# Projections and search counts in 64-row tiles, around the last pair of scores of a period

## The chip, the cores and the metric

The kernel runs on one core of one Trainium2 chip. The metric is the device time of one execution in microseconds (us), the median of several runs.

## What is computed

The input is `x` of 16 batches with 512 tokens of 256 values. Each token is normalised (`xn`), and then

```python
out = x + attention(xn) + ffn(xn)
# attention: q = rms_norm(xn @ Wq.T), k = rms_norm(xn @ Wk.T), v = xn @ Wv.T, 16 heads of 16 values,
#            softmax(q k / 4) v, then @ Wo.T
# ffn: scores = layer_norm(xn) @ centroids.T; for each of 8 experts in turn the 1024 tokens
#      with its highest scores that are not yet taken; routed + w2(gelu(w1(layer_norm(routed))))
```

All values are float32. The kernel multiplies projections as three products of a high and a low part of each factor (`PRODUCTS`).

## The kernel before, in words

The program of each of the five engines is written out by hand, and semaphores order them. There are two stages one after the other: attention with the routing of the tokens (`attention_and_routing`), then the experts (`experts`), which the change leaves as they are.

**Periods.** Attention goes through 128 periods, 8 for each batch `b` (`PERIODS`); `at` is the number of a period and `kk = at % 8` its place in the batch. A period makes four blocks of scores, `heads(e, b, 4 * kk)` to `heads(e, b, 4 * kk + 3)` (L481 to L494). A block is two matmuls at once, one on SBUF rows 0 to 63 and one on rows 64 to 127, each 512 columns wide, into the two banks of `S[n % 2]`. ScalarE takes the exponential of each block (`softmax`, L704 to L708) into `prob`. There are two `S` buffers, so a block waits until the exponential of the block two before it has ended (`s_exp`). Two `weigh` calls per period (L496 to L508) multiply the exponentials of the period before with `v` into `pv`, in four tiles of 32 output rows.

On TensorE a period is written as: block 0, block 1, two `weigh`, block 2, block 3, one projection, the work on `x` of a later batch, one search matmul. The last ten periods (`lean`) have another order.

**Projections.** In each period up to batch 14 there is one: of q or k for half of the heads (`project_qk`, L437: six matmuls 512 columns wide into `W[0]` or `W[1]`), of v (`project_v`, L456) or of the output (`project_o`, L466), these two with twelve matmuls of 256 columns. `qk_at` and `v_at` give the period. `W` has two buffers of one PSUM bank each and the projections alternate between them. One period later VectorE transposes a q or k result (`turn_raw`, L837) or copies a v result (`copy_v`, L861); ScalarE copies an output result (`evict_o`, L694).

**Work on x.** In periods 0 to 31 a later batch is prepared: VectorE takes moments and normalises (`norm_x`, L784), TensorE transposes (`turn_x`, L412) and computes routing scores (`score_x`, L424), VectorE keeps them (`keep_score`, L822). They share the PSUM bank `R`. `turn_x` of half 0 waits for `s_sT`, the first step of `keep_score`.

**Search.** From period 32 on (`ROUTE`) the tokens of one expert are found in 12 periods (`ROUNDS`); `routed(at)` gives expert `ex` and round `i`. In rounds 0 to 10 VectorE counts for seven candidate bounds (`ask`: `ge`, L942, then `part_cnt`, L945), TensorE sums over partitions with a matmul of 7 columns against ones (L539, in `route_tensor`), and in the next period VectorE reads the sum (`answer`, L950). Round 11 (`choose`) has three small matmuls (L542 to L544). In round 0 of the next expert VectorE first works on ties (`choose_ties`, L963 to L974), and in round 1 it places the tokens found (`place`, L976). TensorE waits at the search matmul for `r_pc`, `r_ch` or `r_last`.

## Time and profile before

| | |
|---|---|
| three runs | 1067.08, 1067.27, 1067.78 us |
| median | 1067.27 us |
| span of the profiled execution, first to last instruction | 1066.4 us |
| what a run has around a span | 0.7 to 1.4 us |
| busy share of the span: PE, DVE, ACT, POOL | 96%, 76%, 70%, 67% |

The profile names PE for matmuls of TensorE, PEld for its weight loads, which can run beside matmuls, DVE for VectorE, ACT for ScalarE and POOL for GpSimd. The span is the yardstick of a sum over instructions; the time of a run is the span and what lies around it. Ends of matmuls are modelled, their starts are recorded. A release in brackets tells how long the engine had been idle and whose work ended that.

### The profile page before, as it was taken

How to read it: one execution, taken by the hardware profiler on the slowest of the kernel's cores; microseconds unless marked ns; L12 is line 12 of the kernel's file. 1: busy time of each engine (PE TensorE's matmuls, PEld its weight loads, DVE VectorE, ACT ScalarE, POOL GpSimd, SP SyncE). 2: the span in 40 equal slices, each digit the busy share in tenths (PEclk: the TensorE clock that was granted, in tenths of full speed). 3: DMA queues.
4: the chain of work that ended last, by engine and by line, in shares of the span. 5: the costliest groups of instructions: out<-in, count | busy, mean ns of one | idle time of the engine just before them, and what ended most of it. 6: DMA issues, size and time to landing. Idle time of an engine off the chain costs nothing.

```text
span 1066.4 us, 20796 instructions
## 1 busy us (share of the span) xinstructions
PE 1028.9 (96%) x7222; PEld 671.1 (63%) x7222; DVE 810.5 (76%) x1893; ACT 745.4 (70%) x966; POOL 716.1 (67%) x753
## 2 busy tenths in 40 slices
PE   4889999999999999999999988999999999999997
PEld 4445555544554455454545433598889999988897
DVE  8999897787777777777867777696877777687861
ACT  3678888888888888888888876764655455465550
POOL 5677878677767777677677755667656676766434
PEclk9999999999999999999999999999999999999999
DMA  4644744453543533534444355143524344442313
GB/s 152 202 150 139 255 158 143 156 167 115 181 148 116 204 127 129 189 121 160 156 154 168 115 190 182 49 136 61 129 45 124 85 90 95 84 129 50 65 21 40
DMA packets 83530, 138.15 MB, mean 130 GB/s; under 512 B 9936, under 2 KB 35792, under 8 KB 83408
## 3 DMA queue, kind: packets, MB, share of 16 engines
q1 hardware_dynamic: 54560, 103.05, 28.1%
q0 software_dynamic: 12288, 16.79, 9.2%
q10 hardware_dynamic: 16560, 16.78, 4.8%
q8 instruction: 66, 1.08, 0.4%
q14 instruction: 56, 0.46, 0.1%
HBM read 86.25 MB, written 50.33 MB: 128 GB/s over the span
## 4 chain that ended last, share of the span: by engine, by line
PE 88%; DVE 7%; issue 2%; POOL 1%; ACT 1%; POOLq 0%; ACTq 0%; DVEq 0%
PE pv L507 19%; PE W L1487 17%; PE S L1473 17%; PE S L492 14%; PE W L451 9%; PE W L476 5%; PE W L462 4%; DVE xb L787 2%; ACT prob L708 1%; PE R L421 1%; PE R L1459 1%; PE pv L1459 1%; DVE xb L1031 1%; PE R L432 0%; DVE raw L842 0%
## 5 line engine op out<-in xcount | busy, mean ns | idle before, releaser
L708 ACT ACTIVATE prob<-S 128x1024 f32<-128x1024 f32 x512 | 496.5, 1025 | 96.5 <-PE S L492 95.7
L507 PE MATMUL pv<-prob,v 128*17 128x512 f32 x2048 | 247.6, 597 | 0.5 <-DVE oT L875 0.5
L492 PE MATMUL S<-stq,stk 64*128 64x512 f32 x1024 | 194.4, 452 | 6.0 <-ACT prob L708 4.4
L492 PEld LDWEIGHTS S<-stq,stk 64*128 64x128 f32 x1024 | 84.4, 184 | 129.7 <-ACT prob L708 111.2
L1750 POOL DMA_INDIRECT out<-prob,order_rows x64 | 106.4, 1662 | 53.0 <-DVE prob L1689 42.0
L507 PEld LDWEIGHTS pv<-prob,v 128*17 128x17 f32 x2048 | 46.0, 96 | 112.6 <-issue 111.8
L1549 ACT ACTIVATE wq_act<-S,b 128x512 f32<-128x512 f32 x64 | 43.9, 688 | 94.1 <-PE S L1473 90.3
L1212 POOL TENSOR_TENSOR sq<-raw 128x512 f32<-128x512 f32 x62 | 64.7, 1044 | 62.0 <-DVE raw L842 36.8
L1473 PE MATMUL S<-raw_nT,xT_w 128*128 128x512 f32 x384 | 91.1, 395 | 0.0
L1242 POOL TENSOR_TENSOR lo<-full,hi 128x512 fp32r<-128x512 f32 x62 | 80.2, 1293 | 5.0
L1473 PEld LDWEIGHTS S<-raw_nT,xT_w 128*128 128x128 f32 x384 | 71.6, 188 | 17.7 <-issue 1.7
L1473 PE MATMUL S<-hi,xT_w 128*128 128x512 f32 x256 | 81.7, 395 | 0.0
L1218 POOL TENSOR_TENSOR raw<-raw,rs 128x512 f32<-128x512 f32 x31 | 33.5, 1079 | 55.9 <-ACT rs L692 55.9
L875 DVE STREAM_TRANSPOSE oT<-pv 128x512 f32<-128x512 f32 x64 | 45.4, 710 | 26.2 <-PE pv L507 21.6
L1765 POOL TENSOR_TENSOR e_va<-e_mv,eps_ln 128x4 f32<-128x4 f32 x16 | 8.2, 515 | 74.3 <-DVE e_mv L1607 74.3
L950 DVE TENSOR_SCALAR_CACHE_REDUCE gem<-R 128x7 f32<-128x7 f32 x77 | 12.5, 162 | 59.9 <-PE R L539 59.4
L787 DVE TENSOR_SCALAR xb<-xb,mv,rstd 128x256 f32<-128x256 f32 x64 | 56.2, 937 | 0.8 <-POOL rstd L1188 0.8
L1549 ACT ACTIVATE wk_act<-S,b 128x512 f32<-128x512 f32 x64 | 43.8, 686 | 16.7 <-PE S L1473 15.8
L942 DVE SCALAR_TENSOR_TENSOR ge<-R,cand 128x448 bf16<-128x448 f32 x77 | 53.1, 690 | 2.8
L1473 PEld LDWEIGHTS S<-hi,xT_w 128*128 128x128 f32 x256 | 48.1, 188 | 11.2
L1487 PE MATMUL W<-xh,prob_hid 128*128 128x256 f32 x256 | 51.7, 285 | 0.0
L1487 PE MATMUL W<-xh,stk 128*128 128x256 f32 x256 | 51.6, 285 | 0.0
(257 smaller groups left out, 2582.1 us busy)
## 6 DMA issues: line engine op xcount, KB each, us to landing
stk<-parts SPq DMA_DIRECT2D x93, 256.0 KB, 3.5
stq<-parts SPq DMA_DIRECT2D x93, 256.0 KB, 4.3
xT<-in_w SPq DMA_DIRECT2D x32, 512.0 KB
parts<-hi SPq DMA_DIRECT2D x63, 256.0 KB, 2.1
parts<-lo SPq DMA_DIRECT2D x63, 256.0 KB, 2.1
out<-ao ACTq DMA_DIRECT2D x32, 256.0 KB, 3.6
xb<-in_x ACTq DMA_DIRECT2D x13, 512.0 KB, 4.1
xb<-in_x SPq DMA_DIRECT2D x2, 512.0 KB, 4.9
```

The source lines that it names most:

```text
L451: ins = e.matmul(W[i % 2][:, :], w[n][pw][:, d, u * P:(u + 1) * P], (xh, xl)[px][nb % 2][:, d, :], start=(j == 0), stop=(j == 5))
L476: ins = e.matmul(W[i][:, c * D:(c + 1) * D], (onh, onl)[px][:, u, at:at + P], w["o"][pw][:, u, :], start=(j == 0), stop=(j == 5))
L492: ins = e.matmul(S[n % 2][:, h, :], stack["k"][u][64 * h:64 * h + 64, p, c * P:(c + 1) * P], stack["q"][u][64 * h:64 * h + 64, p, :], star ...
L507: ins = e.matmul(pv[32 * j:32 * j + VW, :], v[b % 2][:, c, 8 * u + 4 * g + j, :], prob[(2 * t + j // 2) % RING][:, j % 2, :], start=(c == ...
L708: e.activation(prob[n % RING][:, :, :], S[n % 2][:, :, :], ACT.Exp).then_inc(s_exp, 1)
L787: ins = e.tensor_scalar(xb[m % XB][:, c, :], xb[m % XB][:, c, :], mv[m % 2][:, c, 0:1], rstd[m % 2][:, c:c + 1], ALU.subtract, ALU.mult)
L1212: e.tensor_tensor(sq[:, n, :], raw[u][:, n, :], raw[u][:, n, :], ALU.mult).then_inc(s_sq, 1)
L1242: e.tensor_tensor(lo[:, i, :], full[:, i, :], hi[:, i, :].bitcast(F32), ALU.subtract).then_inc(s_lo, 1)
L1473: ins = e.matmul(up[fc % UP], w1[pw][d][:, fc // 4, fc % 4 * P:(fc % 4 + 1) * P], nT[n % 2][px][:, d, :], start=(i == 0), stop=(i == 5))
L1487: ins = e.matmul(down[c % 2][:, 0:D], hid[n % 2][ph][fc][:, c * P:(c + 1) * P], w2[pw][fc // 4][:, fc % 4 * D:(fc % 4 + 1) * D], start=(fc ...
L1549: e.activation(act[fc % UP], up[fc % UP], ACT.Gelu_apprx_tanh, bias=b1[:, n // U, fc:fc + 1]).then_inc(f_act, 1)
L1750: e.indirect_dma_start(out=out, out_offset=bass.IndirectOffsetOnAxis(ap=order[:, CH * n + c:CH * n + c + 1], axis=0), in_=y[u][:, c, :], i ...
```

## The change

- One tensor `Wb` holds both banks of `W`; `crossed` is the first 256 columns of each. From period 1 on, except in the lean periods, a projection goes into `crossed`.
- `row_tiles` makes a projection of pairs of matmuls of 256 columns, one on rows 0 to 63 and one on rows 64 to 127, that write to different banks. In its first run (`turn` 0) the upper rows write bank 0 and the lower rows bank 1, in its second they change places. A run is 12 matmuls; there are 24 per projection.
- `start_projection` stands before block 3 and `end_projection` behind it.
- Both halves of `crossed` are written by each projection, so `start_projection` waits (`wait_drained`) until the projection before it has been read.
- `route_tensor` is cut into two halves of 64 rows. Half 0 stands between block 2 and `start_projection`, and has the wait for the search; half 1 stands behind `end_projection`. The work on x comes last in a period.
- VectorE does `turn_raw` or `copy_v` as the first thing of a period, ahead of the search.

```diff
-    W = [ps(f"W{i}", [P, N]) for i in range(2)]
+    Wb = ps("W", [P, 2, N])
+    W = [Wb[:, i, :] for i in range(2)]
+    crossed = Wb[:, :, 0:D]
...
+    def row_tiles(e, operands, n, i, turn):
+
+        for j in range(6):
+            for h in range(2):
+                c = h ^ turn
+                ins = e.matmul(crossed[:, c, :], *operands(n, i, j, c, slice(64 * h, 64 * h + 64)),
+                               start=(j == 0 and turn == 0), stop=(j == 5 and turn == 1))
+        return ins
...
+    def start_projection(e, at):
+
+        kind, n, i = projected(at)
+        wait_drained(e, *projected_before(at))
+        if kind == "o":
+            e.wait_ge(s_onl, 2 * n + 2)
+            row_tiles(e, o_operands, n, i, 0).then_inc(s_straight, 1)
+        else:
+            e.wait_ge(s_xl, 2 * n + 2)
+            row_tiles(e, qk_operands if kind == "qk" else v_operands, n, i, 0).then_inc(s_straight, 1)
+
+    def end_projection(e, at):
+
+        kind, n, i = projected(at)
+        e.wait_ge(s_straight, straight_by(at))
...
-    def route_tensor(e, ex, i):
+    def route_tensor(e, ex, i, h):
+
+        def half(to, weights, moving, first):
+            r = slice(64 * h, 64 * h + 64)
+            return e.matmul(to, weights[r, :], moving[r, :], start=(h == 0 and first), stop=(h == 1),
+                            skip_group_check=True)
+
+        if h == 0:
+            if ex == E - 1:
+                e.wait_ge(r_last, 1)
+            elif i < STEPS:
+                e.wait_ge(r_pc, STEPS * ex + i + 1)
+            else:
+                e.wait_ge(r_ch, 3 * ex + 3)
...
                 if not lean:
                     heads(e, b, 4 * kk + 2)
+                ex, i = routed(at)
+                asked = ex is not None and (ex < E - 1 or i == 0)
+                if asked:
+                    route_tensor(e, ex, i, 0)
+                if projected(at) and not lean:
+                    start_projection(e, at)
                 heads(e, b, 4 * kk + 3)
...
+                if projected(at) and not lean:
+                    end_projection(e, at)
+                elif projected(at):
                     project_o(e, b - 1, kk - 4)
+                if asked:
+                    route_tensor(e, ex, i, 1)
```

In the order below, `pv` is a weigh, `S` a block of scores, `W` a projection, `R` the search. TensorE before, a period with a projection of q in the search, from block 2 to the next weigh:

```order
L492 MATMUL S<-stq,stk 128x512 [waits s_exp]
L492 MATMUL S<-stq,stk 128x512
L451 MATMUL W<-xh,wq 128x512 [waits s_raw,s_xl]
L451 MATMUL W<-xl,wq 128x512
L451 MATMUL W<-xh,wq 128x512 x2
L451 MATMUL W<-xl,wq 128x512
L451 MATMUL W<-xh,wq 128x512
L539 MATMUL R<-part_cnt,ones_h 128x7 [waits r_pc]
L492 MATMUL S<-stq,stk 128x512 [waits s_exp]
```

The same place after the change:

```order
L574 MATMUL S<-stq,stk 128x512 [waits s_exp]
L574 MATMUL S<-stq,stk 128x512
L612 MATMUL R<-part_cnt,ones_h 128x7 [waits r_pc]
L527 MATMUL W<-xh,wq 128x256 [waits s_xl,s_raw]
L527 MATMUL W<-xh,wq 128x256
L527 MATMUL W<-xl,wq 128x256 x2
L527 MATMUL W<-xh,wq 128x256 x4
L527 MATMUL W<-xl,wq 128x256 x2
L527 MATMUL W<-xh,wq 128x256 x2
L574 MATMUL S<-stq,stk 128x512 [waits s_exp]
L574 MATMUL S<-stq,stk 128x512
L527 MATMUL W<-xh,wq 128x256 [waits s_straight]
```

The first half of the search and twelve matmuls of the projection now stand between block 2 and block 3, and the wait for the search stands ahead of both.

VectorE before, round 0 of the search for a new expert, with the read of a projection behind the search:

```order
L965 TENSOR_SCALAR need<-R 128x1 [waits r_tie]
L966 SCALAR_TENSOR_TENSOR csum<-R,zero 128x64
L968 TENSOR_TENSOR R<-R,csum 128x64 [waits r_place]
L970 SCALAR_TENSOR_TENSOR R<-R,need,eq 128x64 [waits r_place]
L972 TENSOR_TENSOR sel<-gt,R 128x64 [waits r_place]
L974 TENSOR_TENSOR R<-R,sel 128x64 [waits r_sel]
L930 SCALAR_TENSOR_TENSOR R<-R,scores 128x64 [waits r_sel,r_split]
L931 MEMSET R 128x1
L942 SCALAR_TENSOR_TENSOR ge<-R,cand 128x448 [waits r_key]
L945 TENSOR_REDUCE part_cnt<-ge 128x7 [waits r_ge]
L866 COPY v<-W 128x32x16 [waits s_pv,s_vp]
```

After the change:

```order
L968 COPY v<-W 128x32x16 [waits s_pv,s_vp]
L1066 TENSOR_SCALAR need<-R 128x1 [waits r_tie]
L1067 SCALAR_TENSOR_TENSOR csum<-R,zero 128x64
...
L1043 SCALAR_TENSOR_TENSOR ge<-R,cand 128x448 [waits r_key]
L1046 TENSOR_REDUCE part_cnt<-ge 128x7 [waits r_ge]
```

The copy of v moved from behind `part_cnt`, for which TensorE waits, to the head of the period.

## Rows read from the trace of the kernel before

**Rows 1.** The page: busy time, share of the span and instructions; then the granted clock.
```profile
PE 1028.9 (96%) x7222; PEld 671.1 (63%) x7222; DVE 810.5 (76%) x1893; ACT 745.4 (70%) x966; POOL 716.1 (67%) x753
...
PEclk9999999999999999999999999999999999999999
```
**Rows 2.** Stages: start:end, length, busy PE, PEld, DVE, ACT, POOL, clock, DMA share, GB/s.
```profile
38.00:209.00 171.00, 167.06 (x1348) 87.24 (x1348) 149.62 (x347) 142.11 (x176) 137.86 (x142) 1.00 0.50 170
209.00:619.00 410.00, 409.10 (x2922) 203.88 (x2920) 311.01 (x779) 348.23 (x402) 296.14 (x310) 1.00 0.43 151
```
**Rows 3.** Waits from 209 to 619 us: who waited for whom, in total, times, longest.
```profile
PEld S L492 <- ACT prob L708: 72.3, 85, 0.9
ACT prob L708 <- PE S L492: 60.4, 129, 1.1
DVE gem L950 <- PE R L539: 59.4, 58, 1.3
```
**Rows 4.** Timeline of ACT, 303.5 to 309.3: start, us, engine, line, what [idle before <-releaser].
```profile
304.31 1.94 ACT L708 ACTIVATE prob<-S 128x1024 f32<-128x1024 f32 x2 [0.59 <-PE S L492]
306.59 1.94 ACT L708 ACTIVATE prob<-S 128x1024 f32<-128x1024 f32 x2 [0.34 <-PE S L492]
309.12 1.03 ACT L708 ACTIVATE prob<-S 128x1024 f32<-128x1024 f32 x1 [0.59 <-PE S L492]
```
**Rows 5.** Timeline of the weight loads (PEld), the same stretch.
```profile
303.77 0.30 PEld L492 LDWEIGHTS S<-stq,stk 64*128 64x128 f32 x4 [0.85 <-ACT prob L708]
304.43 0.30 PEld L462 LDWEIGHTS W<-wv,xh 128*128 128x128 f32 x2 [0.37 <-issue]
...
306.05 0.44 PEld L492 LDWEIGHTS S<-stq,stk 64*128 64x128 f32 x4
306.73 0.13 PEld L507 LDWEIGHTS pv<-prob,v 128*17 128x17 f32 x8 [0.24 <-issue]
...
308.57 0.30 PEld L492 LDWEIGHTS S<-stq,stk 64*128 64x128 f32 x4 [0.85 <-ACT prob L708]
```
**Rows 6.** Timeline of the matmuls (PE), the same stretch.
```profile
304.78 0.28 PE L462 MATMUL W<-wv,xl 128*128 128x256 f32 x1
...
305.82 0.28 PE L462 MATMUL W<-wv,xl 128*128 128x256 f32 x1
305.94 0.18 PE L539 MATMUL R<-part_cnt,ones_h 128*128 128x7 bf16 x1
```
**Rows 7.** Timeline of PE, 318.8 to 320.5: a projection of q behind block 3.
```profile
318.86 0.50 PE L451 MATMUL W<-xh,wq 128*128 128x512 f32 x1
319.20 0.39 PE L451 MATMUL W<-xl,wq 128*128 128x512 f32 x1
319.43 0.62 PE L451 MATMUL W<-xh,wq 128*128 128x512 f32 x2
319.88 0.39 PE L451 MATMUL W<-xl,wq 128*128 128x512 f32 x1
```
**Rows 8.** Timeline of PE, 267.1 to 267.6: the three small matmuls of round 11.
```profile
267.39 0.18 PE L542 MATMUL R<-gt_cnt,ones_h 128*128 128x1 bf16 x1
267.43 0.19 PE L543 MATMUL R<-eq,below 128*128 128x64 bf16 x1
267.45 0.19 PE L544 MATMUL R<-eq,ones_h 128*128 128x64 bf16 x1
```
**Rows 9.** Timeline of DVE, 303.5 to 309.3: an ordinary round of the search.
```profile
306.17 0.17 DVE L950 TENSOR_SCALAR_CACHE_REDUCE gem<-R 128x7 f32<-128x7 f32 x1 [1.02 <-PE R L539]
...
307.30 0.62 DVE L945 TENSOR_REDUCE part_cnt<-ge 128x7 bf16<-128x448 bf16 x1
307.84 0.68 DVE L866 COPY v<-W 128x512 f32<-128x512 f32 x1
```
**Rows 10.** Timeline of DVE, 267.5 to 276: rounds 0 and 1 of expert 1.
```profile
267.68 0.16 DVE L965 TENSOR_SCALAR need<-R 128x1 f32<-128x1 f32 x1 [2.05 <-PE R L544]
...
270.65 0.62 DVE L945 TENSOR_REDUCE part_cnt<-ge 128x7 bf16<-128x448 bf16 x1
...
272.70 0.23 DVE L983 TENSOR_TENSOR_SCAN csum<-R,zero 128x64 f32<-128x64 f32 x1
...
274.76 0.62 DVE L945 TENSOR_REDUCE part_cnt<-ge 128x7 bf16<-128x448 bf16 x1
```
**Rows 11.** Timelines of DVE and of PEld, 326.9 to 329: round 0 of expert 2.
```profile
328.06 0.62 DVE L945 TENSOR_REDUCE part_cnt<-ge 128x7 bf16<-128x448 bf16 x1
...
327.85 0.30 PEld L492 LDWEIGHTS S<-stq,stk 64*128 64x128 f32 x4 [0.85 <-ACT prob L708]
```
**Rows 12.** Timelines of DVE and PEld, 211 to 218: the first round of the search.
```profile
213.29 0.62 DVE L945 TENSOR_REDUCE part_cnt<-ge 128x7 bf16<-128x448 bf16 x1
...
211.22 0.30 PEld L492 LDWEIGHTS S<-stq,stk 64*128 64x128 f32 x4 [0.85 <-ACT prob L708]
...
213.96 0.10 PEld L539 LDWEIGHTS R<-part_cnt,ones_h 128*128 128x128 bf16 x1 [0.85 <-DVE part_cnt L945]
...
217.12 0.30 PEld L492 LDWEIGHTS S<-stq,stk 64*128 64x128 f32 x4 [0.85 <-ACT prob L708]
```
**Rows 13.** Timeline, 99.3 to 101: a period with kk = 3 ahead of the search.
```profile
100.12 0.63 PE L421 MATMUL R<-ident,xb 128*128 128x128 f32 x4 [0.25 <-DVE sT L826]
```

More of the change, by code:

```diff
@@ L117, in v_at, with is_lean, set_up, projected @@
     return PERIODS * (nb - 1) + 2 + i
+def is_lean(at):
+    return at >= PERIODS * (B - 1) - 2
+def set_up(nb, i):
+    return nb == 0 or (nb == 1 and i < 2)
+def projected(at):
+    b, kk = divmod(at, PERIODS)
+    for m in (b + 1, b + 2):
+        for i in range(4):
+            if m < B and qk_at(m, i) == at and not set_up(m, i):
+                return "qk", m, i
+    for i in range(2):
+        if b + 1 < B and v_at(b + 1, i) == at:
+            return "v", b + 1, i
+    return ("o", b - 1, kk - 4) if b and kk in (4, 5) else None
+def projected_before(at):
+    return next((projected(t) for t in reversed(range(at)) if projected(t)), ("qk", 1, 1))
+def straight_by(at):
+    return sum(1 for t in range(at + 1) if projected(t) and not is_lean(t))
 def squares_at(nb, u):
@@ L524, in shift_tensor @@
         e.wait_ge(g_in, 64 * (n + 1))
[L526 to L533 removed]
+    def route_tensor(e, ex, i, h):
[8 more added lines that the diff above has]
+                e.wait_ge(r_pc, STEPS * ex + i + 1)
+            else:
+                e.wait_ge(r_ch, 3 * ex + 3)
+        if i == 0 and ex:
+            half(R[:, NT:2 * NT], below, sel, True)
+            ins = half(R[:, 2 * NT:3 * NT], ones_h, sel, False)
+            if h:
+                ins.then_inc(r_rank, 1)
@@ L534, in route_tensor @@
         if ex == E - 1:
-            e.matmul(R[:, 3 * NT:4 * NT], below[:, :], sel_last[:, :], start=True, stop=True)
-            e.matmul(R[:, 4 * NT:5 * NT], ones_h[:, :], sel_last[:, :], start=True, stop=True).then_inc(r_rank, 1)
+            half(R[:, 3 * NT:4 * NT], below, sel_last, False)
+            ins = half(R[:, 4 * NT:5 * NT], ones_h, sel_last, False)
+            if h:
+                ins.then_inc(r_rank, 1)
         elif i < STEPS:
-            e.wait_ge(r_pc, STEPS * ex + i + 1)
@@ L539, in route_tensor @@
-            e.matmul(R[:, 0:CAND], ones_h[:, :], part_cnt[:, :], start=True, stop=True).then_inc(r_cnt, 1)
-        else:
-            e.wait_ge(r_ch, 3 * ex + 3)
-            e.matmul(R[:, 0:1], ones_h[:, :], gt_cnt[:, :], start=True, stop=True)
-            e.matmul(R[:, NT:2 * NT], below[:, :], eq[:, :], start=True, stop=True)
-            e.matmul(R[:, 2 * NT:3 * NT], ones_h[:, :], eq[:, :], start=True, stop=True).then_inc(r_tie, 1)
+            ins = half(R[:, 0:CAND], ones_h, part_cnt, not (i == 0 and ex))
@@ L546, in order_tensor @@
+            if h:
+                ins.then_inc(r_cnt, 1)
+        else:
+            half(R[:, 0:1], ones_h, gt_cnt, True)
+            half(R[:, NT:2 * NT], below, eq, False)
+            ins = half(R[:, 2 * NT:3 * NT], ones_h, eq, False)
+            if h:
+                ins.then_inc(r_tie, 1)
     def order_tensor(e, i):
@@ L629, in tensor_program @@
                     turn_x(e, scored(at - 2), 1)
-                ex, i = routed(at)
-                if ex is not None and (ex < E - 1 or i == 0):
-                    route_tensor(e, ex, i)
         weigh(e, 16 * B - 2)
@@ L1104, in vector_program @@
                         shift_vector(e, 2 * b + kk // 4)
+                for m in (nb, nb + 1):
+                    for i in range(4):
+                        if m < B and qk_at(m, i) + 1 == at:
+                            turn_raw(e, m, i)
+                for i in range(2):
+                    if nb < B and v_at(nb, i) + 1 == at:
+                        copy_v(e, nb, i)
                 ex, i = routed(at)
@@ L1138, in vector_program @@
                         sum_squares(e, nb, u)
-                for i in range(2):
-                    if nb < B and v_at(nb, i) + 1 == at:
-                        copy_v(e, nb, i)
                 if b and kk == 1:
```

61 lines of the change are left out of this document (32 added, 29 removed).

## The prediction

> **What bounds the kernel now.** I read the page first: PE is busy for 96% of the span at a granted clock of 1.00 throughout [rows 1], so TensorE looks like the bound. The table of stages splits attention into 38 to 209 us with work on x, and 209 to 619 us with the search [rows 2]. PE is busy there for 409.1 of 410.0 us, but that includes time in which a matmul waits for its weights. The waits say more: block loads waited 72.3 us for exponentials and exponentials 60.4 us for blocks [rows 3]. The two engines wait for each other.
>
> One period in the timelines shows the chain. Block 2 starts its loads at 303.77 [rows 5], ScalarE starts on it at 304.31, and its exponential and that of block 3 end 1.94 later, at 306.25 [rows 4]. Block 1 of the next period needs the buffer of block 3. Four loads begin at 306.05 and take 0.44 instead of the 0.30 at 303.77 [rows 5]; a load is 0.19 long, so the second pair starts at 306.30, 0.05 behind the exponential. The weigh loads follow at 306.73 and the next block 2 at 308.57 [rows 5]. So 0.54 + 1.94 + 0.05 + 0.43 + 1.84 = 4.80 us, which is the period, 308.57 - 303.77. **The projection is not on this chain.** It stands between block 3 and block 0, beside the exponentials. TensorE's own work is as long to within some 0.02 us, which is why PE reads as full. Shorter work off the chain is then worth nothing, and anything that makes block 3 late makes every period longer.
>
> How late may block 3 be? The second exponential starts at 306.25 - 1.02 = 305.23, or 1.46 behind the loads of block 2. An exponential starts 0.54 behind exposed loads, of which 0.11 is the load, so 0.43 behind a matmul whose weights are there. Block 3 may start at 1.46 - 0.43 = 1.03 us.
>
> **The change part by part.** Times here are us behind the loads of block 2.
>
> Switches. The projection and the search before cost a change from 64 to 128 rows and back: 0.11 from the search matmul to the next loads (305.94 to 306.05) [rows 5, 6] and 0.11 for the load, each time. The change takes both away in the search stage, some 0.43 us of TensorE per period. It saves nothing on the chain, whose own two changes (to weigh and back) stay. In the periods up to 31 with a transpose of x, that transpose has 128 rows and stands where the search stood: as many changes as before, no gain.
>
> Row-tile pairs. Twelve projection matmuls of 256 columns step by 0.116 (304.78 to 305.82, nine steps) [rows 6]. A block's pair costs what one matmul of 512 columns costs: block 2 to the projection's load is 0.66 for two pairs [rows 5], and a single matmul with an exposed load is followed after 0.34 [rows 7]. So I price a pair of 256 columns as one such matmul, 0.116; bounds are 0.11, the exposed time of one load, and 0.22, if the two loads of a pair, of 128 columns each, come one behind the other. I take 0.116, since loads of a block's pair begin together [rows 5]. One run is six pairs: 0.70. A projection is 1.39, as before.
>
> Block 3, without a search. Behind block 2 the next matmul can start at 0.34 [rows 7], so block 3 stands at 0.34 + 0.70 = 1.04. That is 0.01 later than it may be: nothing.
>
> Block 3, with half 0 of the search. A 7-column matmul is short (0.03 from one to the next [rows 8]), but the projection's first weights on the same rows can only load when it has begun: 0.11 exposed. No row shows this step; bounds are 0.03, if that load needs no time of its own, and 0.22, if the rows first have to empty. I take 0.11. Block 3 stands at 1.15, the second exponential at 1.58, and the period is 4.92 instead of 4.81: 0.11 more. TensorE's own sum is then some 4.7, so ScalarE's chain decides. Of the 84 search periods (32 to 115) 67 are ordinary: 67 x 0.113 = 7.6 us. Bounds 0 and 15.
>
> Round 11 has three small matmuls in each half, 0.07 more, less 0.05 by which three matmuls at the end already lengthen the period today: 7 x 0.13 = 0.9.
>
> Waits of the search. In an ordinary round VectorE now reads the projection first. The last pair ends at 1.15 + 0.32 + 0.58 + 0.28 = 2.33 (block 3 with the self-wait below, five steps, the last matmul); read 0.68, answer and ask 1.75 (306.17 to 307.92) [rows 9]: `part_cnt` is there at 4.8, ahead of the next block 2 at 4.92. In round 0 it is not. Expert 1's `part_cnt` ends at 271.27, expert 2's at 328.68 where block 2 loads at 327.85, so 0.83 behind [rows 10, 11]. That hurts nobody today, because the wait stands 2.2 behind block 2. Now the read comes first (0.68, less 0.14 since TensorE is done sooner than with the search at its end), so `part_cnt` ends at about 1.37. Then come three small matmuls, a load (0.18) and the run (0.70): block 3 at 2.33, and the exponential 1.30 late instead of 0.04. For experts 1 to 6: 6 x 1.25 = 7.5 us. Round 1 places tokens first: from 272.70 to 275.38 is 2.68 [rows 10]. The last pair of round 0 ends at 2.33 + 0.32 + 0.58 + 0.28 = 3.51; with a read (kk = 1, experts 2, 4 and 6) `part_cnt` comes at 6.9, while the next block 2 loads at 2.76 + 1.02 + 0.05 + 0.43 + 1.84 = 6.1. Block 3 is then 0.7 late three times: 2.1 us. With kk = 5 there is no read and it comes at 0.14, in time. The first round of all ended at 213.91, 2.69 behind block 2 at 211.22, and TensorE waited 0.85 for it [rows 12]. With the read (0.6) ahead it comes at 3.3; the exponential then starts at 4.6, and the period is 8.0 instead of 5.9 (to 217.12): 2.1 us. If VectorE's order should relieve it somewhere, these three sum to 6; if it slides, to 16. What is queued behind the wait are the run, block 3 and through it ScalarE.
>
> The drain. `start_projection` waits for the last projection's read. VectorE reads it at the head of the period, from 2.3 to 3.0, and the next run starts at 4.92 + 0.4: two us of room. `evict_o` on ScalarE begins when that is free, some 2.5, in its gap of 0.34 and 0.59 [rows 4]. Both cost nothing while VectorE isn't behind.
>
> Self-wait. `end_projection` waits for the end of the first run, whose last matmul is 0.28 long and starts 0.12 ahead of block 3. So its first load can't go ahead during block 3: 0.09. In the search stage TensorE has that time. In the 27 periods with a transpose of x TensorE is the bound: 27 x 0.09 = 2.4.
>
> Work on x. With kk = 3 `copy_v` (0.68) now goes ahead of `norm_x` and `keep_score`, for which `turn_x` waits even today [rows 13]. Three periods, 0.65 each: 2.0. The other periods have the transpose of q or k ahead of it already.
>
> **Sum:** 7.6 + 0.9 + 7.5 + 2.1 + 2.1 + 2.4 + 2.0 = 24.6 on a span of 1066.4, so 1091.0; the median of the runs is 0.9 above the span: **1092 us**.
>
> The Trainium skill, "TensorEngine Tiling (Array Packing)", Key Properties, says that changing the tiling mode drains TensorE; the trace agrees with 0.11 per change. By that rule alone the change would be a gain, which is the first rival. "TensorE: Matmul & The Clock Gate", LDWEIGHTS, says that a load takes as long for 32 rows as for 128, since columns count; by it twice as many loads would be twice the load time, unless those of two row groups run together. The trace only shows that they begin together.
>
> **The rivals.**
>
> *TensorE's own work decides, and the switches pay (faster).* For it: 96% busy, and its own sum equals the period. Against it: in the search stage block 1's loads come 0.05 behind an exponential [rows 4, 5]. It decides only if that load had come no sooner without the wait. Saved 0.43 less 0.11 for half 0, over 85 periods: 27 us, so 1040; with the waits of rounds 0 and 1 some 1050.
>
> *Half 0 is free.* If its load and the first one of the run go beside the end of block 2, and pairs step by 0.11, the ordinary term and that of round 11 go: 1067.3 + 16 = 1083.
>
> *Pairs don't run side by side.* At 0.22 a pair, block 3 is 0.64 later in 85 periods (54 us), and the 27 PE-bound periods lose 1.3 each (35): 1180.
>
> *No difference.* Half 0 free and the search's results early enough, because VectorE has 1.02 us of idle time per round [rows 9]: 1067 to 1069. Against it: round 0 needs 3.2 us of VectorE in a row behind the read [rows 10].
>
> **How the numbers follow.** The forecast has 0.60, half 0 free 0.20, pairs in sequence 0.07, the switches pay 0.08, no difference 0.05. About 0.2%, or 2 us, can be told from no change here. The first three are slower by more than that: 0.87. Range: the bounds of the forecast (ordinary 0 to 15, waits 6 to 16, the rest 3 to 7) give 1076 to 1106; with half 0 free and other such waits in it, and 0.2 left out, 1070 to 1114.
>
> **What would show it.** Right: ordinary search periods of 4.9 us in which the load of block 1 still comes 0.05 behind an exponential; PE less busy, idle ahead of block 1; in rounds 0 a load of the search that waits for `part_cnt` and a period above 6 us; periods up to 31 within 0.1 of today, except kk = 3. Wrong: ordinary periods below 4.75, so that the chain through ScalarE isn't one; pairs that step by more than 0.13; a projection that waits for the read of the one before.

## The result, and the profile after

The changed kernel takes 1094.41 us (median of 4 runs, 1094.13 to 1094.79), the kernel before on the same chip 1067.17 (1067.00 to 1067.78). The ratio is 1.0254, with an interval of 1.0240 to 1.0268: **slower by 27 us**, where 1092 was forecast with a range of 1070 to 1114. The profiled execution has a span of 1092.4 us against 1066.4.

The page, against [rows 1]:

```profile
PE 1046.8 (96%) x9076; PEld 712.5 (65%) x9076; DVE 798.7 (73%) x1893; ACT 755.2 (69%) x966; POOL 715.9 (66%) x753
...
PEclk9899999999999999999999999999999999999999
```

The share of PE reads the same, 96%, in a kernel that is 26 us longer, so the page alone says nothing of the cause. Two things moved: there are 1854 more matmuls (each with its load), and one of the slices of the clock reads 8. The stage of the search, from 215 to 643 us, against the second line of [rows 2] (start:end, length, busy PE, PEld, DVE, ACT, POOL, clock, DMA share, GB/s), shows more:

```profile
215.00:643.00 428.00, 419.39 (x4246) 233.20 (x4250) 301.42 (x772) 352.03 (x398) 291.68 (x306) 1.00 0.42 142
```

PE is now idle for 8.6 us of the stage, against 0.9. The waits of the same stretch, against [rows 3] (who waited for whom, total us, times, longest):

```profile
PEld S L574 <- ACT prob L806: 93.1, 166, 0.9
...
ACT prob L806 <- PE S L574: 65.7, 95, 4.4
...
PEld R L612 <- DVE part_cnt L1046: 13.3, 16, 3.6
```

Loads of blocks wait more for exponentials than before (93.1 against 72.3): TensorE has more room off the chain, and nobody uses it. The third line is new: half 0's load waits 13.3 us for VectorE's counts, 16 times.

**An ordinary period.** The loads from 318.83 on, against [rows 5]:

```profile
318.83 0.19 PEld L574 LDWEIGHTS S<-stq,stk 64*128 64x128 f32 x2 [0.85 <-ACT prob L806]
318.94 0.19 PEld L527 LDWEIGHTS W<-wo,onh 64*128 64x128 f32 x1
319.16 0.09 PEld L612 LDWEIGHTS R<-part_cnt,ones_h 64*128 64x128 bf16 x1
...
319.77 0.28 PEld L574 LDWEIGHTS S<-stq,stk 64*128 64x128 f32 x2
...
321.49 0.19 PEld L574 LDWEIGHTS S<-stq,stk 64*128 64x128 f32 x2 [0.30 <-ACT prob L806]
321.91 0.13 PEld L589 LDWEIGHTS pv<-prob,v 128*17 128x17 f32 x8 [0.24 <-issue]
...
323.75 0.19 PEld L574 LDWEIGHTS S<-stq,stk 64*128 64x128 f32 x2 [0.85 <-ACT prob L806]
```

And ScalarE's row for blocks 2 and 3, against [rows 4]:

```profile
319.37 2.07 ACT L806 ACTIVATE prob<-S 128x1024 f32<-128x1024 f32 x2 [0.80 <-PE S L574]
```

This is the chain of the prediction with one link longer. Two exponentials in a row take 2.07 instead of 1.94, since the second now waits 0.13 for block 3, whose loads come 0.94 behind those of block 2 and not right behind them. Block 1 still loads 0.05 behind the exponential (319.37 + 2.07 = 321.44, load at 321.49), weigh 0.42 behind that, the next block 2 1.84 behind weigh. The period is 323.75 - 318.83 = 4.92; the mean of the 67 ordinary ones is 4.96.

**A round 0.** Expert 1 (loads; the stretch from one block 2 to the next):

```profile
277.94 0.18 PEld L574 LDWEIGHTS S<-stq,stk 64*128 64x128 f32 x2 [0.85 <-ACT prob L806]
279.26 0.09 PEld L612 LDWEIGHTS R<-sel,below 64*128 64x128 bf16 x1 [1.13 <-DVE part_cnt L1046]
...
283.96 0.18 PEld L574 LDWEIGHTS S<-stq,stk 64*128 64x128 f32 x2 [0.85 <-ACT prob L806]
284.32 0.09 PEld L612 LDWEIGHTS R<-part_cnt,ones_h 64*128 64x128 bf16 x1 [0.17 <-DVE part_cnt L1046]
```

TensorE stands for 1.13 us at half 0, with run 0 and block 3 queued behind it, and the period is 283.96 - 277.94 = 6.02; the mean of the six rounds 0 was 4.84 before. The last line is round 1 with kk = 5, which I had in time; it waits 0.17. Three rounds 6 with kk = 2 wait too, which I had not seen coming:

```profile
309.17 0.09 PEld L612 LDWEIGHTS R<-part_cnt,ones_h 64*128 64x128 bf16 x1 [0.15 <-DVE part_cnt L1046]
```

With the first round, the six rounds 0, the six rounds 1 and these three, all 16 of the waits are named.

**The first round**, in the loads and in windows of the clock (columns as above):

```profile
213.89 0.19 PEld L574 LDWEIGHTS S<-stq,stk 64*128 64x128 f32 x2 [0.85 <-ACT prob L806]
217.63 0.10 PEld L612 LDWEIGHTS R<-part_cnt,ones_h 64*128 64x128 bf16 x1 [3.56 <-DVE part_cnt L1046]
...
223.36 0.18 PEld L574 LDWEIGHTS S<-stq,stk 64*128 64x128 f32 x2 [0.85 <-ACT prob L806]
```
```profile
213.90:217.50 3.60, 0.48 (x6) 0.17 (x2) 3.41 (x9) 1.02 (x1) 1.63 (x2) 0.98 0.77 254
217.50:221.00 3.50, 3.36 (x30) 3.23 (x32) 0.95 (x3) 1.03 (x1) 2.35 (x3) 0.53 0.79 269
221.00:223.40 2.40, 2.40 (x23) 0.56 (x21) 2.25 (x7) 1.94 (x2) 0.10 (x1) 1.00 0.39 148
```

A wait of 3.56 us, and behind it a stretch with a granted clock of 0.53, so nearly all of it at 1.2 GHz and not 2.4. The period is 9.47 us; [rows 12] have 5.90.

The table adds up the periods by class (a period is the distance between two loads of block 2; each sum is the difference from a second profile of the kernel before, span 1066.1, which is an experiment below). Its last three columns are the first three experiments.

| us, all periods of a class | forecast | changed | whole search | whole in 0, 1, 11 | behind block 3 |
|---|---|---|---|---|---|
| 67 ordinary | 7.6 | 10.7 | 1.7 | 9.8 | 10.5 |
| 7 rounds 11 | 0.9 | 1.1 | 0.0 | 0.0 | 1.6 |
| 6 rounds 0 | 7.5 | 7.1 | -0.1 | 0.1 | 1.4 |
| 3 rounds 1, kk = 1 | 2.1 | 2.2 | 0.1 | 0.1 | 0.7 |
| the first round | 2.1 | 3.6 | 2.1 | 0.5 | 0.5 |
| period 0 | 0 | 0.4 | 1.4 | 0.6 | 0.8 |
| 27 of periods 1 to 31 | 2.4 | 1.8 | 1.7 | 1.7 | 6.6 |
| 4 with kk = 3 | 2.0 | -0.5 | -0.5 | -0.5 | 0.2 |
| 11 from 116 on | 0 | -0.2 | -0.4 | -0.3 | 0.1 |
| sum | 24.6 | 26.2 | 6.0 | 12.0 | 22.3 |

The sums meet the differences of the spans (1092.4, 1072.1, 1078.1 and 1088.4, less 1066.1) within 0.1. The row of 27 rests in part on one period: 0.75 of its 1.8 is period 6, which took 5.70 us in the second profile of before, 6.25 in the first and 6.45 in the changed kernel. The other 26 sum to 1.0.

### The profile page after: what moved, and what is told of

It reads as the page before. It is cut to its first block, busy times and chain, and to the rows that moved or that the text cites. A ratio compares the mean times of both kernels' runs of the same rounds, so it can differ in the third digit from the quotient of the medians.

```text
span 1092.4 us, 24504 instructions
## 1 busy us (share of the span) xinstructions
PE 1046.8 (96%) x9076; PEld 712.5 (65%) x9076; DVE 798.7 (73%) x1893; ACT 755.2 (69%) x966; POOL 715.9 (66%) x753
## 4 chain that ended last, share of the span: by engine, by line
PE 88%; DVE 8%; issue 2%; POOL 1%; ACT 1%; POOLq 0%; DVEq 0%; ACTq 0%
PE pv L589 18%; PE W L1588 17%; PE S L1574 16%; PE W L527 16%; PE S L574 15%; PE R L455 1%; DVE xb L885 1%; PE R L1560 1%; DVE ge L1043 1%; ACT prob L806 1%; PE pv L1560 1%; DVE part_cnt L1046 1%; PE W L505 1%; PE W L483 1%; PE R L466 1%
## 5 line engine op out<-in xcount | busy, mean ns | idle before, releaser
L806 ACT ACTIVATE prob<-S 128x1024 f32<-128x1024 f32 x512 | 506.9, 1026 | 114.7 <-PE S L574 103.8
L574 PE MATMUL S<-stq,stk 64*128 64x512 f32 x1024 | 241.4, 456 | 5.6 <-ACT prob L806 4.0
L574 PEld LDWEIGHTS S<-stq,stk 64*128 64x128 f32 x1024 | 113.5, 186 | 143.4 <-ACT prob L806 132.4
L943 DVE STREAM_TRANSPOSE raw<-W 128x512 f32<-128x512 f32 x58 | 41.4, 714 | 58.0 <-PE W L527 58.0
L1350 POOL TENSOR_TENSOR otok<-oT,rden 128x256 f32<-128x256 f32 x64 | 41.1, 642 | 37.8 <-DVE rden L978 37.8
L527 PE MATMUL W<-xh,wq 64*128 64x256 f32 x464 | 58.5, 304 | 2.7 <-DVE raw L941 2.2
L527 PE MATMUL W<-xh,wk 64*128 64x256 f32 x464 | 55.8, 294 | 0.0
```

The lines of the kernel that those rows point to most:

```text
L527: ins = e.matmul(crossed[:, c, :], *operands(n, i, j, c, slice(64 * h, 64 * h + 64)), start=(j == 0 and turn == 0), stop=(j == 5 and turn ...
L574: ins = e.matmul(S[n % 2][:, h, :], stack["k"][u][64 * h:64 * h + 64, p, c * P:(c + 1) * P], stack["q"][u][64 * h:64 * h + 64, p, :], star ...
L806: e.activation(prob[n % RING][:, :, :], S[n % 2][:, :, :], ACT.Exp).then_inc(s_exp, 1)
```

## The experiments

The theory was that of the prediction: a chain through the two exponentials of blocks 2 and 3 sets the search period; what stands ahead of block 3 delays it once block 3 starts later than about 1.03. The chief rival was that TensorE's sum of work is the bound. Each ratio below is against the kernel before, taken at the same time (medians 1066.9 to 1067.8 us). "Run 4" and the like name the experiments by their numbers here.

### 1. The search's matmuls whole again, at the period's end

`route_tensor` is that of the kernel before, on all 128 rows.

```diff
-                if asked:
-                    route_tensor(e, ex, i, 0)
                 if projected(at) and not lean:
                     start_projection(e, at)
...
                 if asked:
-                    route_tensor(e, ex, i, 1)
+                    route_tensor(e, ex, i)
```

> The changed kernel with the search's matmuls whole again (all 128 rows, behind the projection); the projection stays in two runs around block 3. Theory (waits and loads that stand ahead of block 3 and weigh are the loss, one by one): the six later rounds 0 lose their 1.18 us, the first round most of its 3.6, round 1 its 0.74 (three times), round 11 its 0.17, and an ordinary period keeps only what the pairs of run 0 alone cost a period without a search, 0.025 (periods 27 and 28). That is 24.6 - 67 x 0.025 - about 0.5 = 22 to 23 us off: 1071 to 1074. Rival (the pairs of the projection in front of block 3 are the loss, half 0 rides along): only the rounds with a wait come back, some 14 us: 1080 or more. In the trace: block 3 at 1.04 us behind the loads of block 2 by the theory, at 1.15 by the rival, period 4.83 against 4.95.

Measured: 1072.37 us (1071.49 to 1073.84), ratio 1.0046 (1.0029 to 1.0063), 22.0 below the changed kernel, as expected. Only the first round gave back less than expected, 1.5 of its 3.6 us; the next run shows why. The loads of an ordinary period:

```profile
362.78 0.19 PEld L574 LDWEIGHTS S<-stq,stk 64*128 64x128 f32 x2 [0.85 <-ACT prob L789]
...
363.71 0.19 PEld L574 LDWEIGHTS S<-stq,stk 64*128 64x128 f32 x2
...
367.61 0.19 PEld L574 LDWEIGHTS S<-stq,stk 64*128 64x128 f32 x2 [0.85 <-ACT prob L789]
```

Block 3's loads still come 0.93 behind block 2's, with six pairs between them, and the period is 4.83. So the six pairs of run 0 ahead of block 3 cost 0.025 us, and half 0 in addition to them all the rest. The forecast's edge for block 3 (1.03) fits: its later row tile starts at 1.05 here (mean of periods 60 to 66), 0.02 behind it.

### 2. Whole only in rounds 0, 1 and 11

`route_whole` is `route_tensor` of the kernel before.

```diff
-                if asked:
+                split = asked and 2 <= i < STEPS
+                if split:
                     route_tensor(e, ex, i, 0)
...
-                if asked:
+                if split:
                     route_tensor(e, ex, i, 1)
+                elif asked:
+                    route_whole(e, ex, i)
```

> The changed kernel, but in rounds 0, 1 and 11 the search's matmuls are whole, at the period's end, as before; rounds 2 to 10 keep half 0 ahead of block 3. Theory (each wait of half 0 for VectorE costs its own period): 6 x 1.15 + 3 x 0.72 + 3 x 0.2 + 7 x 0.15 + 3.5 = 14.2 us off, 1080 (1078 to 1082); the ordinary rounds stay at 4.95 us. Rival (the late rounds only take up slack, and the ordinary ones pay in their place): under 6 us off, 1088 or more.

Measured: 1079.95 us (1079.63 to 1082.29), ratio 1.0126 (1.0109 to 1.0143): 14.5 off where 14.2 was expected. Rounds 0, 1 and 11 return to what they were, the ordinary periods stay at 4.95. The waits of half 0 and the ordinary delay are separate costs that add.

Its first round also tells what the clock costs, beside that of the run before. In both the search is whole and stands at the period's end, and its load waited for `part_cnt` equally long, 1.71 us in the former and 1.73 in the latter. Windows of 219 to 221 us, first of the run with the search whole throughout:

```profile
219.00:221.00 2.00, 2.00 (x16) 0.52 (x16) 1.90 (x7) 1.94 (x2) 1.58 (x3) 0.57 0.89 282
```

and of this one:

```profile
219.00:221.00 2.00, 2.00 (x24) 0.79 (x18) 1.90 (x7) 1.43 (x3) 1.92 (x3) 1.00 0.84 304
```

With the clock fallen to 0.57 the period is 8.02 us, with 1.00 it is 6.37. That difference, 1.65 us, is what one fall of the clock costs in this place. VectorE's read ahead of the search, which both have, costs the other 0.5 (run 8 has the same with the read alone).

### 3. Both runs behind block 3

```diff
-                if asked:
-                    route_tensor(e, ex, i, 0)
-                if projected(at) and not lean:
-                    start_projection(e, at)
                 heads(e, b, 4 * kk + 3)
+                split = asked and 2 <= i < STEPS
+                if split:
+                    route_tensor(e, ex, i, 0)
+                if projected(at) and not lean:
+                    start_projection(e, at)
                 if projected(at) and not lean:
                     end_projection(e, at)
...
-                if asked:
+                if split:
                     route_tensor(e, ex, i, 1)
+                elif asked:
+                    route_whole(e, ex, i)
```

> The changed kernel with both runs behind block 3; the search in halves around the two runs in rounds 2 to 10, also behind block 3, and whole at the period's end in rounds 0, 1 and 11. All row tiles and switches of the changed kernel are there in the ordinary rounds, only nothing stands ahead of block 3. Theory: TensorE's tiles cost nothing while block 1's load is due later than their end; the search period falls back to 4.80 to 4.81 us, 67 x 0.148 + 14 us come off and the first 32 periods keep their +2.6, the last ones their -1.3: 1067 to 1070. Rival (fewer changes of the tile size gain time once they are off the critical place): TensorE is done 0.2 to 0.4 us earlier in a period, and if that mattered to the chain the period would be 4.5 to 4.6: 1045 to 1055. Rival (the row tiles themselves slow block 3 or weigh): 1075 or more.

Measured: 1090.46 us (1089.93 to 1090.86), ratio 1.0219 (1.0202 to 1.0236). **The theory missed by 20 us.** The time lies in the range of the last rival, but not by its mechanism: the row tiles don't slow block 3, which is on time again (its matmuls start 0.34 behind the loads of block 2, as before), and the ordinary period is 4.96 all the same. The loads show where the time went:

```profile
301.95 0.18 PEld L527 LDWEIGHTS W<-xh,wq 64*128 64x128 f32 x1
302.41 0.19 PEld L527 LDWEIGHTS W<-xh,wq 64*128 64x128 f32 x2 [0.27 <-PE W L527]
...
303.09 0.18 PEld L574 LDWEIGHTS S<-stq,stk 64*128 64x128 f32 x1
303.20 0.09 PEld L612 LDWEIGHTS R<-part_cnt,ones_h 64*128 64x128 bf16 x1
303.21 0.31 PEld L574 LDWEIGHTS S<-stq,stk 64*128 64x128 f32 x3
303.88 0.13 PEld L589 LDWEIGHTS pv<-prob,v 128*17 128x17 f32 x8 [0.37 <-issue]
```

Run 1 waits for the end of run 0, because they cross banks. Behind block 3 there is nothing to cover that self-wait: no load for 0.27 us. Block 0 of the next period starts with its first half at 303.09 and its second with the rest at 303.21, and block 1 and weigh are pushed back. The exponentials alone would have let weigh go 0.14 sooner. So the rearrangement seems to have brought in a cost of its own, and this run by itself can't say whether row tiles are dear.

### 4. The same without the self-wait

Each row tile now writes one bank in both runs, so the sums land in the wrong places; the work is the same. The wait moves behind run 1, where run 0 is long done.

```diff
-                ins = e.matmul(crossed[:, c, :], *operands(n, i, j, c, slice(64 * h, 64 * h + 64)),
+                ins = e.matmul(crossed[:, h, :], *operands(n, i, j, c, slice(64 * h, 64 * h + 64)),
...
     def end_projection(e, at):
-        e.wait_ge(s_straight, straight_by(at))
...
                 if split:
+                    e.wait_ge(s_straight, straight_by(at))
                     route_tensor(e, ex, i, 1)
```

> The run with everything behind block 3, in which every row tile now writes its own bank in both runs, so that run 1 need not wait for run 0 (the sums land in the wrong places; the work is the same). In that run the load of run 1 began 0.34 us after the last pair of run 0 instead of 0.11, block 0 of the next period began 0.13 us later than in before and the period was 4.95. Theory (that miss is the self-wait of run 1, no longer hidden by block 3): 0.23 us come off TensorE's part of a period, block 0 is early enough again, search period 4.80 to 4.81, the first 31 periods 5.42 to 5.45: 84 x 0.15 + 27 x 0.21 = 18 off 1090.5, 1071 to 1074. Rival (row tiles behind block 3 are slower for another reason, such as the halves beside block 0): period stays at 4.90 or more, over 1083. Rival (row tiles win TensorE time that the chain can use): under 1060.

Measured: 1068.85 us (1068.12 to 1069.47), ratio 1.0011 (1.0002 to 1.0020). The mechanism held: the ordinary period is 4.807, the periods 1 to 31 without kk = 3 are 5.415, and rounds 0 and 11, 4.84 and 4.86 before, are 4.80 too. The time is below the 1071 to 1074 expected: 21.6 us came off and not 18. About 2 us of the difference are in rounds 0, 1 and 11, which fell by 0.22 to 0.28 each and not by 0.15. The self-wait, exposed, costs 0.15 us per ordinary search period and 0.24 (5.652 - 5.415) per period with x. (The edit also takes away the crossing of the banks itself; no run parts the two.) Without it **1803 more matmuls, in row tiles, cost nothing** that shows in the search periods. Nor do they bring anything: block 0 loads on the mean 1.98 behind block 2 instead of 2.28 (periods 60 to 66), and the chain keeps its 4.81.

```profile
298.90 0.20 PEld L573 LDWEIGHTS S<-stq,stk 64*128 64x128 f32 x2
299.44 0.18 PEld L573 LDWEIGHTS S<-stq,stk 64*128 64x128 f32 x2 [0.34 <-ACT prob L829]
```

Here TensorE's loads stand idle for 0.34 ahead of block 1 (second line), until the exponential ends. In the kernel before block 1's was the second pair of a row of four without a gap [rows 5].

### 5. Half 0 alone ahead of block 3

The kernel of run 4, with half 0 of rounds 2 to 10 moved ahead of block 3.

```diff
-                heads(e, b, 4 * kk + 3)
                 split = asked and 2 <= i < STEPS
                 if split:
                     route_tensor(e, ex, i, 0)
+                heads(e, b, 4 * kk + 3)
```

> The run with everything behind block 3 and no self-wait (1068.9), but with half 0 of the search ahead of block 3 in rounds 2 to 10, and nothing else there. Theory (half 0 delays block 3 by one row tile's exposed load, whatever stands around it): block 3 about 0.11 later, 67 x 0.11 to 0.12 = 7.4 to 8 on: 1076 to 1077; search period of rounds 2 to 10 at 4.92. Rival (half 0 costs only among the pairs of run 0): 1069 to 1070.

Measured: 1068.94 us (1068.33 to 1069.48), ratio 1.0013 (1.0004 to 1.0023): 0.1 above run 4, so nothing, as the rival had it. The theory fell, by its "whatever stands around it". The matmuls:

```profile
301.13 0.50 PE L573 MATMUL S<-stq,stk 64*128 64x512 f32 x2
301.52 0.18 PE L611 MATMUL R<-part_cnt,ones_h 64*128 64x7 bf16 x1
301.52 0.51 PE L573 MATMUL S<-stq,stk 64*128 64x512 f32 x2
```

ScalarE's row, of the two exponentials that follow:

```profile
301.68 1.94 ACT L829 ACTIVATE prob<-S 128x1024 f32<-128x1024 f32 x2 [0.35 <-PE S L573]
```

Block 3 starts 0.39 behind block 2, far ahead of 1.03, and the exponentials take 1.94 together. Two things are seen. Half 0 delays block 3's later row tile by only 0.04 here (0.38 against 0.34, means of periods 60 to 66), and not by 0.11. And block 3 has some 0.65 us of room: run 0 uses it up at a price of 0.025, half 0 alone uses none that matters, and both together cost 0.15. The costs don't add; what exceeds the edge does.

### 6. Half the projection's products left out of the kernel before

The lines of `project_v`; `project_qk` and `project_o` have the same from period 32 on.

```diff
-            for j in range(6):
+            half = nb and v_at(nb, i) >= ROUTE
+            for j in range(3 if half else 6):
```

> The kernel before, in which the projections from period 32 on leave out the products of the second 128-row half (three of six matmuls), so that TensorE has about 0.6 us less to do in every such period. Theory (the chain of exponentials, block 2's loads, block 3 and weigh bounds the search period, not the sum of TensorE's work): the period stays at 4.80 us and the time at 1065 to 1068. Rival (TensorE, busy for 97% of the span, is the bound, so that any of its time taken away is won): 80 x 0.65 = 52 us off, about 1015.

Measured: 1065.97 us (1065.58 to 1067.54), ratio 0.9990 (0.9981 to 1.0000). The stage in windows (212 to 616 us), and the longest wait from 209 to 619 us:

```profile
212.00:616.00 404.00, 369.44 (x2505) 149.25 (x2504) 308.43 (x774) 337.00 (x398) 291.46 (x307) 1.00 0.44 151
```
```profile
PEld S L495 <- ACT prob L711: 131.0, 169, 0.9
```

PE is idle for 34.6 us of 404, and the ordinary period is 4.802 against 4.805. **This settles the first rival**: in the search stage of the kernel before, TensorE's time off the chain is worth nothing. It turned into waiting for exponentials (131.0 us, against 72.3 [rows 3]).

### 7. The kernel before, profiled again

No edit.

> The kernel before, unchanged, profiled a second time. The run that halved the projections from period 32 on showed period 0, whose work it does not touch, at 8.05 us with a granted clock of 0.5, where the first profile of before had 5.45 at 1.0. Theory (the clock in period 0 is a matter of chance after the pause of the set-up at 34 to 37 us, and no cost of the change): the median stays 1067, and period 0 is at 5.4 with the clock at 1.0 or near 8 with it at 0.5. Rival (only programs that touch the projections fall there): 5.45 again. It also shows how far the kk = 3 periods (5.49 in before, 5.26 in that run, 5.15 in the changed kernel) move by themselves: if they are below 5.3 here, half of the changed kernel's gain there is none.

Measured: 1067.79 us (1067.01 to 1068.49), ratio 0.9999 (0.9989 to 1.0008), and period 0 at 8.23 us, not 5.45. Its window of 38 to 42 us:

```profile
38.00:42.00 4.00, 4.00 (x12) 2.33 (x12) 2.36 (x4) 1.58 (x2) 3.88 (x5) 0.50 0.37 135
```

and that of the changed kernel:

```profile
38.00:42.00 4.00, 2.08 (x16) 1.95 (x18) 1.86 (x4) 0.76 (x1) 3.79 (x4) 0.50 0.43 154
```

The clock falls to 0.50 in both. In the first profile of before it had not, and period 0 took 5.45; yet the spans of the two profiles are 1066.4 and 1066.1, since 1.9 of the 2.8 us come back by period 32. Measured against this profile period 0 of the changed kernel costs 0.4 and not the 3.2 that the first comparison gave, although its `start_projection` did wait for a VectorE that was behind, in the loads:

```profile
39.91 0.29 PEld L527 LDWEIGHTS W<-xh,wq 64*128 64x128 f32 x2 [2.73 <-DVE raw L941]
```

The kk = 3 periods are 5.27 here against 5.49, and that is a single one: period 3, with 5.20 against 6.13.

### 8. The kernel before, with VectorE's read first

The same lines are gone from behind the search.

```diff
             for kk in range(PERIODS):
...
+                for m in (nb, nb + 1):
+                    for i in range(4):
+                        if m < B and qk_at(m, i) + 1 == at:
+                            turn_raw(e, m, i)
+                for i in range(2):
+                    if nb < B and v_at(nb, i) + 1 == at:
+                        copy_v(e, nb, i)
                 ex, i = routed(at)
```

> The kernel before with one part of the change alone: VectorE reads the projection (turn_raw, copy_v) at the head of the period instead of behind the search and the norms. Theory (the late periods' and the kk = 3 periods' gain of the changed kernel, 1.3 + 1.4 us, comes from this order): 1064.5 to 1066, search period 4.80. Rival (it comes from the smaller load on the banks, or is chance): 1067 within 0.5. Rival (a head of the period that waits for TensorE delays the search's compare, 0.7 us later): rounds 0 and 1 wait, 1070 or more.

Measured: 1067.80 us (1067.39 to 1068.81), ratio 1.0004 (0.9995 to 1.0014). The theory of a gain fell; the first rival holds, no difference: this order gains nothing by itself. The first round pays 0.5 here as in run 2, which confirms the share of the read in it.

### 9. The changed kernel, with VectorE's read behind the search

The reverse of the edit before, in the changed kernel: `turn_raw` and `copy_v` stand where the kernel before had them.

> The changed kernel, but VectorE reads the projection where before read it, behind the search's answers and the norms. Theory (run 0 needs both banks drained, and only the read at the head of the period is early enough): run 0 waits in the periods where VectorE's queue is long, kk = 3 and 4 of the first 32 by 1 to 3 us each and rounds 0, 1 and 11 by some tenths more: 1100 to 1125. Rival (VectorE has the slack anyway, the order is indifferent): 1094 within 2.

Measured: 1106.17 us (1105.37 to 1106.88), ratio 1.0363 (1.0348 to 1.0379), 11.8 above the changed kernel. Waits from 41 to 225 us:

```profile
PEld W L527 <- DVE v L968: 9.4, 4, 2.8
```

The four kk = 3 periods hold it, with 8.06 us each against 5.15: their run 0 waits up to 2.8 us for `copy_v`. In the search nothing changed (rounds 0, 1 and 11 within 0.05 of the changed kernel), against the expectation. The waits from 214 to 620 us show why:

```profile
PEld R L612 <- DVE part_cnt L1046: 7.6, 13, 2.5
...
PEld W L527 <- DVE raw L943: 3.5, 7, 0.5
```

Half 0 waits 7.6 us in all instead of 13.3, since `part_cnt` comes earlier, and now run 0 behind it waits up to 0.5 for the read. In round 0 of expert 2 half 0 loads 0.80 behind block 2 and not 1.32 behind it, run 0 then stands for 0.48, and the period is 6.01 us as before that edit. With both ahead of block 3, whichever VectorE does second holds it up. The wait of `start_projection` for the drained banks is thus dangerous where VectorE has a long queue, and the read at the head of the period is what the change needed in the kk = 3 periods.

### 10 and 11. Block 2 between the two weighs

A try for a kernel that beats both: the chain loses one weigh, if block 2 goes ahead of the second.

```diff
+                between = at >= ROUTE and not lean
+                if between:
+                    heads(e, b, 4 * kk + 2)
                 if at:
                     weigh(e, 2 * at - 1)
...
-                if not lean:
+                if not lean and not between:
                     heads(e, b, 4 * kk + 2)
```

First in the kernel before:

> The kernel before with block 2 between the two weighs from period 32 on (outside the lean periods), a try to shorten the chain itself: the exponential of block 2 no longer waits for the second weigh. The chain of waits loses about 0.9 us a period, but TensorE gets two more changes between weigh and blocks, about 0.1 each, and its own work between the loads of block 2 fills 4.8 us already. Theory (TensorE's sum stands right behind the chain): 4.9 to 5.0, 84 x 0.1 to 0.2 = 8 to 17 on: 1076 to 1085. Rival (the chain alone is the bound, and TensorE has slack in its load and idle times): under 4.7, 1058 or less.

Then with row tiles and no self-wait (the kernel of run 4):

> The same order of blocks and weighs in the kernel with everything behind block 3 and no self-wait (the projection's sums in the wrong places). If TensorE's sum is the bound of this order, the row tiles' shorter projection (12 pairs at 0.115 against 12 matmuls at 0.113 plus two changes) shows for the first time: 0.1 to 0.2 us a period under the run before it, 1062 to 1075. Rival (the order is bound by the chain, or the tiles save nothing): the same as the run before it within 2.

Measured: 1093.99 us (1093.73 to 1094.60), ratio 1.0246 (1.0229 to 1.0263), and 1078.02 us (1077.78 to 1078.53), ratio 1.0097 (1.0080 to 1.0114). The window of 212 to 620 us of the first, its longest wait, and the loads of blocks 0 and 1, and of block 2:

```profile
212.00:620.00 408.00, 407.43 (x2726) 183.51 (x2726) 292.04 (x736) 325.33 (x378) 275.87 (x290) 1.00 0.42 142
```
```profile
PEld S L492 <- ACT prob L711: 134.5, 158, 0.9
```
```profile
301.75 0.30 PEld L492 LDWEIGHTS S<-stq,stk 64*128 64x128 f32 x4
...
303.39 0.18 PEld L492 LDWEIGHTS S<-stq,stk 64*128 64x128 f32 x2 [0.85 <-ACT prob L711]
```

The ordinary period is 5.12, above the 4.9 to 5.0 expected, so this order loses outright. PE reads as full, but it did so in the kernel before as well, so that shows no bound. The loads show another chain: block 2 waits for the exponential of block 0 of its own period (its loads come 1.64 behind those of block 0), and block 0 stands behind the projection. So this order has put the projection on the chain.

In the second kernel the ordinary period is 4.89: here the same row tiles that are worth nothing in run 4 **bring 0.23 us per period**, 16 us in all. From block 3's loads to the next block 0's, the stretch with the projection and the search, it is 1.75 us instead of 2.06 (means of periods 60 to 66). (The second has VectorE's read first as well, which gains nothing by itself in run 8.) That is the gain which the first rival counted on. It exists where the projection lies on the chain. The sum is still above 1067, so none of these versions beats the kernel before.

## Why the prediction was right, and where not

- **What bounds the kernel: right.** The chain through ScalarE is confirmed from both sides. Less TensorE work off the chain gives 0.9 us, by its interval 0 to 2 (run 6), a block 3 behind its edge lengthens each period (runs 1, 5). What the two saved changes of tile size gave TensorE shows only as more waiting of block 1 for the exponential (run 4).
- **Ordinary periods: right mechanism, size short.** 0.113 was taken, 0.15 is usual, of which run 0 alone has 0.025 (run 1). The step "block 3 stands at 1.15" came out at 1.175, since the rows of half 0, delayed by its load, run behind the other rows, and the start at 1.04 for pairs alone was really 1.05. Two groups of three had 0.25 and 0.22: rounds 1 with kk = 5, where "in time" was wrong (half 0's load waited 0.17), and rounds 6 with kk = 2, where it waited 0.15 for `part_cnt` as well. Together 10.7 instead of 7.6.
- **Round 11, rounds 0, round 1 with kk = 1: right**, 1.1, 7.1 and 2.2 for 0.9, 7.5 and 2.1. Run 2 takes these three away and leaves the ordinary periods at 4.95. In rounds 0 half 0 was loaded at 1.32, where `part_cnt` was forecast for 1.37.
- **The first round: 3.6 for 2.1.** The forecast missed that TensorE's pause could cost the clock. The wait ended at 3.7 where 3.3 was forecast; of the price, the fall of the clock is some 1.65 if it costs here what it cost between runs 1 and 2. That leaves 1.9 for the wait, which was priced at 2.1 for a shorter one, so the two don't add up exactly; this stays open.
- **Self-wait: about half of the forecast.** The 27 periods rose by 1.8 for 2.4, but without period 6, which moves by itself, by 1.0, or 0.04 each for 0.09. No run takes the self-wait alone out of the changed kernel, so that this 0.04 is the self-wait is argued and not shown. In the search it was rightly priced at nothing; behind block 3, where nothing covers it, it costs 0.15 to 0.24 (runs 3, 4).
- **Work on x: wrong.** "Three periods, 0.65 each" came out at -0.5 for all four. `copy_v` at the head takes a time in which VectorE had waited, and `turn_x` did not come later. Against the first profile of before it even looked like a gain of 1.4; against the second it is 0.5, and run 8 shows that the read at the head alone gives none.
- **The drain: right by its condition.** "While VectorE isn't behind": in period 0, which also has the new projection (it is in use from there on, not from period 1), it was, by 2.7 us, though that cost only 0.4 more than the same period of before at the same clock. Run 9 shows the other side: four periods that wait, at 2.9 each, and rounds 0 whose wait only moves from half 0 to the drain.
- **The rivals.** "The switches pay" fell: TensorE's time isn't wanted (run 6), though the switches do cost it: 0.43 us per period was priced, block 0 loads 0.30 earlier without them (run 4), and 0.23 is won per period where the projection is on the chain (run 11). "Half 0 is free" is true exactly where run 0 isn't ahead of block 3 as well (run 5). "Pairs in sequence" fell with the step of 0.117 (run 1): run 0's twelve matmuls delay block 3 by 0.7, not 1.3. "No difference" fell with rounds 0.

The total, 27.2 us against 25 forecast, is good in part by luck, since errors cancel: 3.1 more in the ordinary periods and 1.5 in the first round, 2.5 less for the work on x and 0.6 less for the self-wait. Of the 2.5 us between 1092 and the measured 1094.4, 1.4 are in the span (1092.4 for 1091.0); the rest is that the median of the runs lies 2.0 above the span of the profiled one, and not 0.9.

## What to carry to other kernels

When two engines hand a chain back and forth, work out how late each link may be before it moves the end; an edit that only shifts work up to that edge is free, the next small one past it costs in full, and the two prices can't be measured separately and added. A wait moved to an earlier place in an in-order queue must be priced at its worst instance, here in 16 rounds of 84, and with what stands behind it. Before a difference in a few periods is given to an edit, profile the unchanged kernel once more: here one period moved by 2.8 us by itself, and the whole time didn't.

## What the runs showed of the hardware

- A pause of TensorE can cost more than its length. After 3.6 us in which PE was busy for 0.48, the next 3.5 us had a granted clock of 0.53 (1.2 GHz for most of it, instead of 2.4), and the step of a pair went from 0.117 to 0.21 us (the six pairs of run 0 begin their loads at 217.71, block 3 begins at 218.95). Whether it falls after a given pause varies: behind the same search load, after waits of 1.71 and 1.73 us, it fell in run 1 and stayed in run 2, and the same period 0 of the same kernel ran once at 1.00 and once at 0.50.
- The two row tiles go on independently. In the changed kernel half 0's load delays block 3's matmul on its rows to 1.175, while the other rows start theirs at 1.05, and in run 5 the two stand 0.04 apart (0.38 and 0.34). A block, whose exponential needs both, has the later.
- Pairs of row tiles step by 0.117 us for 256 columns (run 0 of run 1's ordinary periods), what one matmul on all 128 rows takes (0.116 [rows 6]): two loads of 64 rows, 0.19 us each, run beside each other and beside the matmuls.
